# The rest's factors fetched by ScalarE's DMA queue instead of SyncE's, in two bursts of four

**Profiler page.** How to read it: one execution, slowest core, us unless ns; L and a number is a source line. 1 busy time by engine, 2 the same in 40 slices (tenths; PEclk the granted TensorE clock), 3 DMA queues, 4 the chain that set the end, 5 groups by cost and what they waited for, 6 DMA issues and landing times.

```text
span 251.8 us, 4822 instructions
## 1 busy us (share of the span) xinstructions
PE 224.1 (89%) x1764; PEld 174.6 (69%) x1764; DVE 161.1 (64%) x205; ACT 118.6 (47%) x213; POOL 106.1 (42%) x103
## 2 busy tenths in 40 slices
PE   2979999885789599999999789999988898998996
PEld 2768964334365277798887568887846796886995
DVE  5399753936874687589657764996678277743101
ACT  1768132141323553765567453665676443654202
POOL 4777777877877788788788000000000000000000
PEclk9999999995789956999999999999999999999999
DMA  5999126546545664566366635553663466300000
GB/s 147 319 282 315 29 61 169 150 127 181 162 118 150 162 166 102 159 174 168 96 185 153 159 96 176 163 136 109 178 175 97 133 167 165 93 13 1 3 0 0
DMA packets 18479, 34.26 MB, mean 136 GB/s; under 512 B 5923, under 2 KB 8705, under 8 KB 18456
## 3 DMA queue, kind: packets, MB, share of 16 engines
q1 hardware_dynamic: 15288, 33.13, 46.5%
q0 software_dynamic: 3168, 0.82, 2.9%
HBM read 7.50 MB, written 0.00 MB: 30 GB/s over the span
## 4 chain that ended last, share of the span: by engine, by line
SPq 47%; PE 31%; DVE 7%; DMA 7%; issue 5%; ACT 2%; DVEq 0%
SPq L538 29%; SPq L550 15%; PE top_bank L1121 7%; PE sums L1002 7%; DMA right<-left 5%; PE turn_bank L953 3%; SPq L541 2%; PE wides L1104 2%; DVE gram L606 2%; DVE emb L618 1%; DVE prod L674 1%; PE top_bank L1178 1%; PE wides L967 1%; PE wides L1178 1%; DVE prod_lo L689 1%
## 5 line engine op out<-in xcount | busy, mean ns | idle before, releaser
L567 POOL DMA_INDIRECT emb<-tbl,ids_sb x99 | 105.9, 1070 | 32.6 <-issue 29.9
L674 DVE TENSOR_TENSOR prod<-left,right 117x1024 f32<-117x1024 f32 (+1 forms) x36 | 44.1, 1224 | 29.3 <-DMA right<-left 27.6
L800 ACT CAST prod_hi<-prod 117x1024 fp32r<-117x1024 f32 (+2 forms) x42 | 41.8, 994 | 24.2 <-DVE prod L674 21.4
L689 DVE TENSOR_TENSOR prod_lo<-prod,prod_hi 117x1024 fp32r<-117x1024 f32 (+2 forms) x42 | 47.9, 1141 | 2.1 <-ACT prod_hi L800 2.1
L1121 PE MATMUL top_bank<-gram,w_sb 128*128 128x128 f32 x312 | 38.0, 277 | 0.0
L1002 PE MATMUL sums<-prod_hi,pair_hi 117*128 117x512 f32 (+2 forms) x84 | 36.1, 463 | 2.0 <-DVE prod_lo L689 1.3
L1121 PEld LDWEIGHTS top_bank<-gram,w_sb 128*128 128x128 f32 x312 | 36.1, 192 | 1.7 <-issue 1.4
L1002 PE MATMUL sums<-prod_lo,pair_hi 117*128 117x512 f32 (+2 forms) x84 | 32.2, 409 | 0.0
L1002 PE MATMUL sums<-prod_hi,pair_lo 117*128 117x512 f32 (+2 forms) x84 | 32.2, 409 | 0.0
L837 ACT COPY gram<-wides 128x320 f32<-128x320 f32 x60 | 21.3, 439 | 17.7 <-PE wides L1104 14.8
L1002 PE MATMUL sums<-prod,x 117*128 117x512 f32 (+2 forms) x56 | 27.7, 655 | 0.3 <-DVE prod L665 0.3
(11 more groups left out here) (116 smaller groups left out, 261.9 us busy)
## 6 DMA issues: line engine op xcount, KB each, us to landing
right<-left SPq DMA_DIRECT2D x138, 156.0 KB
rest<-left SPq DMA_DIRECT2D x64, 56.0 KB
emb<-tbl,ids_sb POOLq DMA_INDIRECT x99
gram<-small SPq DMA_DIRECT2D x3, 256.0 KB, 4.3
wt<-W_top SPq DMA_DIRECT2D x1, 768.0 KB
right<-left SPq DMA_DIRECT2D x16, 44.0 KB
wt<-W_top SPq DMA_DIRECT2D x1, 512.0 KB
gram<-small SPq DMA_DIRECT2D x2, 240.0 KB, 2.8
```

The lines of the kernel that those rows point to most:

```text
L567: nc.gpsimd.indirect_dma_start(emb[t % 2][:, f, :], None, tables[f], bass.IndirectOffsetOnAxis(ap=ids_sb[:, t, f:f + 1], axis=0)).then_inc ...
L674: nc.vector.tensor_tensor(to[rows, :], left[t % 2][rows, half(h)], factor[rows, :], ALU.mult).then_inc(products_ready, 1)
L689: nc.vector.tensor_tensor(prod_lo[n % LOS][rows, cols], prod[n % PRODS][rows, cols], prod_hi[n % HIS][rows, cols].bitcast(F32), ALU.subtra ...
L800: copy(prod_hi[n % HIS][rows, cols], prod[n % PRODS][rows, cols]).then_inc(hi_ready, 1)
```

**Old kernel.**

| | before |
|---|---|
| median of 3 runs (lowest to highest) | 254.41 us (253.95 to 255.34) |
| the profiled execution: time / span of its records | 253.64 us / 251.8 us |
| TensorE busy | 224.1 us (89%) |
| VectorE busy | 161.1 us (64%) |
| ScalarE busy | 118.6 us (47%) |
| GpSimd busy | 106.1 us (42%) |
| mean TensorE clock granted | 0.959 of full speed |

**Computes.**

```python
M0, D, CIN_SIZE = 39, 16, [128, 128]
e = jnp.stack([tbl_0[ids[:, 0]], ..., tbl_38[ids[:, 38]]], axis=1)     # 512 x 39 x 16
X0 = Xi = e
for W in (L0_rec_W0, L0_rec_W1):            # 39*39 x 128, 39*128 x 128
    z = jnp.einsum('bmd,bnd->bdmn', X0, Xi)
    z = z.reshape(z.shape[0], z.shape[1], M0 * Xi.shape[1])
    Xi = jnp.einsum('bdp,po->bod', z, W)
    res.append(Xi)
z = jnp.sum(jnp.concatenate(res, axis=1), axis=-1)
h = jnp.concatenate([z, dense_ctx], axis=1)
h = jnp.maximum(h @ W_top1 + b_top1, 0.0)
h = jnp.maximum(h @ W_top2 + b_top2, 0.0)
y = h @ W_top3
```

**Change tried.** The eight transfers of the rest leave SyncE's loop. ScalarE gets a function that issues the same transfers with the same sources and destinations, four (one quad) at a step. `rest_steps` places the two steps: for a tile's first half in the two ticks after its `left` is kept, for its second half in the tile's ticks 2 and 3. In ScalarE's order a burst stands behind the rounding of its tick and ahead of the tick's fillers.

```diff
+REST_AFTER = 1
+def rest_steps(at, kept):
+    (t, since), = kept.items()
+    steps = [("rest", t, 0, part) for part in range(PARTS) if at == since + REST_AFTER + part]
+    return steps + [("rest", u, 1, part) for u in range(TILES) for part in range(PARTS) if at == u * HALVES * PASSES + REST_AFTER + 1 + part]
@@ schedule
+    kept = {0: -1}
...
+        kept = {s[1]: at for s in spreads if s[0] == "keep"} or kept
...
         steps += pick_steps(at - PICKS_FROM)
+        steps += rest_steps(at, kept)
@@ block.sync
-                    u = rest_number(t, s)
-                    sp.wait_ge(rest_cleared, 4)
-                    if u >= 2:
-                        sp.wait_ge(products_ready, products_done(number(t, s, FULL) - 2 * PASSES))
-                    for part in range(PARTS):
-                        for j, distance in enumerate(MORE.values()):
-                            rows = slice(part * REST_GROUP + j * REST_RUN, part * REST_GROUP + (j + 1) * REST_RUN)
-                            for side, first in enumerate((EXTRA, FIELDS + EXTRA - distance)):
-                                sp.dma_start(rest[u % 2][side][rows, :],
-                                             columns[first:first + REST_RUN, quad_columns(part)]).then_inc(rest_in[u % 2], 16)
@@ block.scalar
+            def fetch_rest(t, s, part):
+                u, columns = rest_number(t, s), left[t % 2][:, half(s)]
+                wait_left_half(act, t, s)
+                act.wait_ge(rest_cleared, 4)
+                if u >= 2:
+                    act.wait_ge(products_ready, products_done(number(t, s, FULL) - 2 * PASSES))
+                for j, distance in enumerate(MORE.values()):
+                    rows = slice(part * REST_GROUP + j * REST_RUN, part * REST_GROUP + (j + 1) * REST_RUN)
+                    for side, first in enumerate((EXTRA, FIELDS + EXTRA - distance)):
+                        nc.scalar.dma_start(rest[u % 2][side][rows, :],
+                                            columns[first:first + REST_RUN, quad_columns(part)]).then_inc(rest_in[u % 2], 16)
...
+                if s[0] == "rest":
+                    fetch_rest(*s[1:])
```

**Effect.** The edit cost 4.0% of the run time.

The changed kernel is slower: its time is 1.040 of that of the kernel before (95% interval 1.032 to 1.048). The ratios here leave disturbed executions out and the medians do not, so the median of 267.09 us (263.82 to 269.41) lies above it. The profiled execution took 265.7 us, its span is 263.9 us.

What follows compares the result with a forecast made beforehand. SyncE's issuing of DMAs was taken as the bound. Savings of 5 us (tile 0), 5 x 1 us (later halves) and 3 us (last half) made 13 us, less 5 us for bursts: 8 us, giving 246.0 us, range 240.5 to 252.0.

Steps and rivals of the forecast that it cites:

- The first step: SyncE's issuing of DMAs bounds the kernel; its 28 issues take at least 21 of a half's 24 us, moving 8 frees some 6.
- 13 us had been summed: Gain before the bursts' charge: 5 us in tile 0, 5 x 1 us in halves of later tiles, 3 us in the last.
- TensorE's closeness as the next bound: Tile 2's halves: TensorE busy 21.4 and 23.4 of 24.1 us, so halves in tiles 1 to 3 give only 1 to 2.
- The next step: On ScalarE, the moved issues add 6 us to 13 to 15 us of work a half, less than the half's length.
- The step that failed: Bursts of 3 us on ScalarE, twice in a row, ahead of copies for TensorE's fillers: 0.8 us in each of six halves.
- The rival in the forecast: Burst pairs stall TensorE 6 us in six halves, 36 against 13 us saved: about 277 us; slower by over 0.5%: 0.09.

**Why the prediction was wrong.**

The forecast was 246.0 us, 8 us less than before, within 240.5 to 252.0 us; the kernel became 4.0% slower (3.2 to 4.8%), some 10 us.

The first step, that SyncE's stream of issues sets the pace and that 8 of its 28 issues a half are worth taking away, was right. With those transfers left out altogether the kernel took 0.931 of the time before, 17 us less; 13 us had been summed. TensorE's closeness as the next bound was thus judged too strictly, and the forecast had no term for the clock: without the rest's transfers three of four executions had a granted clock of 1.00, against 0.954 to 0.980 in the kernel before.

The next step put the issues on ScalarE "if they cost it as much", at 0.74 to 0.76 us, and found room: 19 to 21 us of work in a half of 24. Both parts of it were too light. An issue took 1.01 us there on average, 64.6 us for 64, while SyncE issued at the same time; with SyncE's right factors left out it took 0.80 us. The Trainium skill, "Perfetto Trace Analysis", section "DMA Instruction — HWDGE (DVE, Sync)", has the issuer lock a shared generator of descriptors for its exclusive use, a wait that is inside the profiled length. The trace agrees that issues get longer when two queues meet (one of SyncE's took 2.62 us beside a burst of 5.51 us); whether the lock or the transfers behind it make them longer, no run here tells apart. And a share of busy time in a half says nothing of a burst: the stream is in order, so what counts is how late the next rounding or copy is.

The step that failed is the charge for the bursts, 0.8 us for each of six halves, 5 us in all. They cost 28 us (1.040 against 0.931), and this is the main cause of the result: bursts of four issues hold ScalarE's stream while SyncE issues too. The mechanism had been named, TensorE waiting for copies that stand behind a burst, but at a sixth of its size. In the trace one such burst left TensorE idle for 5.28 us, with half the clock afterwards for some matmuls. Three measurements give the size its parts:

- With the right factors off SyncE's queue, the same bursts cost 8 us (0.955 against 0.924). The other 20 us of the 28 come only when both queues issue.
- With copies of ScalarE in the bursts' place, no transfer at all, and the stream held for 52 us in total, close to the 49 us of the changed kernel, the kernel lost 18 us (1.002 against 0.931). So about two thirds of the 28 us are the holding itself, and beside SyncE's stream the holding was longer, 49 us against 35 us with SyncE silent. The price grows faster than the holding: 52 us cost 18 us, 69 us cost 41 us (1.091 against 0.931).
- With the same 64 transfers on the same queue but spread over more ticks, the stream was held for 19 us and the kernel took 0.978 (0.968 to 0.988) of the time before. The count of issues is thus not what made the kernel slower than before. How they are grouped and where they stand is; this run changed both, and doesn't tell which of the two it was.

Part of this price is TensorE's clock. The span times the share of the clock that was not granted is the most that the clock can have cost, an estimate. It is 14 and 19 us in the changed kernel's executions of 265.7 and 263.8 us (granted 0.948 and 0.928), nothing in the three executions without the transfers that had 1.00, and 10 to 12 us in the four fastest of those whose copies cost 18 us (0.953 to 0.960). So half to two thirds of the 28 us, at most, is TensorE working more slowly after the stalls; no run holds the clock fixed, and the true share stays open.

The last third, 10 us, is argued, not shown by a run of its own. SyncE's own 155 issues took 140.7 us instead of 127.6 us without the rest's transfers, and VectorE waited for right factors 20.2 us instead of 14.1 us. The spread transfers, with SyncE at 137.7 us and 19.5 us of such waits, lose 12 us against no transfers, so a loss of this size seems to come with the second queue, however it is grouped. These sums are of one execution each, and the traced ones with spread and with no transfers took 245.5 and 245.7 us, so they don't account for the 12 us. A rival is left: the issues held the stream unevenly, 1.7 to 5.2 us a burst, the copies evenly for 3.2 us, and since the price grows faster than the holding, uneven bursts would cost more for the same sum. Holding, traffic and late factors aren't separated within this third.

The rival in the forecast, that each pair of bursts stalls TensorE for its full 6 us, at about 277 us, had the direction and overshot the size; a slower kernel had been given 9 chances in 100. Its mechanism is in the trace, but TensorE stood idle for over 5 us at only two of the eight pairs of bursts (5.29 and 5.28 us). A sign of it was in the rows before: SyncE's issues ran to 1.59 us at most where the median was 0.76, so an issue's length is not a constant.

The Trainium skill, "DMA: Bandwidth & Descriptors", section "Issuing engines are not separate DMA queues", says that issuing on several engines only saves the time on the sequencer that it takes to initiate a DMA. Here that time was worth having, 17 us, but it isn't saved: another sequencer pays it, at 1.01 instead of 0.80 us apiece.

**What to carry to other kernels.**

An issue of a DMA is work of the engine that issues it, in its order: before moving some to a computing engine, price each at what it takes while the other queue issues, and ask what stands directly behind it and who waits for that, not how busy the engine is over the stage. Rather than in bursts ahead of copies that TensorE needs, put the issues one or two at a time where they run beneath long instructions: here the same 64 issues gave 1.040 in fours and 0.978 spread. When SyncE is the bound, a run with the transfers left out shows first what there is to win.

**What the runs showed of the hardware.**

- An issue on ScalarE runs beneath the instruction that ScalarE has already begun: 34.8 of 54.1 us of issues were hidden so when spread, 15.2 of 64.6 us in bursts.
- The same issue took 0.80 us on average with one queue issuing and 1.01 us beside the other, up to 2.85 us; SyncE's mean went from 0.82 us (no rest's transfers) to 0.91 us.
- TensorE's clock fell to half at the end of an idle stretch of 5.28 us: from 151.4 to 158.2 us the granted clock was 0.50, the level of 1.2 GHz.

```profile
151.40:158.20 6.80, 6.42 (x47) 5.51 (x48) 4.30 (x5) 3.71 (x8) 0.00 (x0) 0.50 0.65 179
```
